# Attention: two steps of the leading scores issued together in four row groups over six PSUM banks

## The chip, the cores and the metric

One core of one Trainium2 chip runs the whole program. The metric is the device time of one execution in microseconds. One execution was also profiled; its span runs from the first instruction to the last.

## The reference, cut to what matters

Four layers act on a tensor x of shape (2, 8, 256, 512) in float32: attention over the last axis, a layer of experts, and two spherical convolutions, each on a group-normalised input and each added to x. The change touches the attention alone:

```python
q = _rope(split_heads(_conv(_mcl(x, Wq, bq), q_conv_w, q_conv_b, 3)))
k = _rope(split_heads(_conv(_mcl(x, Wk, bk), k_conv_w, k_conv_b, 3)))
v = split_heads(_conv(_mcl(x, Wv, bv), v_conv_w, v_conv_b, 3))
qk = jnp.einsum('bceqd,bcekd->bceqk', q, k) / math.sqrt(h)
a = jax.nn.softmax(qk, axis=-1)
o = jnp.einsum('bceqk,bcekd->bceqd', a, v)
```

With b = 2 batches, c = 8 channels, e = 8 heads of d = 32 and 512 positions, that is 128 score matrices of 512 x 512.

## The kernel before

`program` (L1774) runs its stages one after another, each in a block that all engines enter and leave together: `front`, then for each of the two batches `conv_qkv` and `attention`, then `project_mix`, `experts`, and `sphere_conv` twice. So `attention` (L680) runs twice.

Within one attention the planes g = 0 to 15 hold four heads each, one head to a group of 32 partitions. GpSimd rotates a plane (`rotate`, L779): two products, two adds, and a subtraction that leaves the low part; the high part goes to `qk[0]`, the low one to `qk[1]`, both with room for KEPT = 4 planes. Plane 0 is rotated for its first 440 columns in `conv_qkv` and for the rest by VectorE (`rotate_first`, L951), which releases `roped_first`.

The scores are computed twice. First for the maxima: `scores` (L814) multiplies 128 queries of a head by its 512 keys in three terms (high-high, low-high, high-low) into one bank of `ps_a`; `maximum` (L964, L968) has VectorE reduce that bank to one column of `nm`. Then transposed: `keys` (L823) does three terms into a bank of `ps_c`, `below_maximum` (L831) subtracts the maxima as a fourth, and ScalarE takes the exponential (`exponentials`, L900, L908) into `pt`. `values` (L853) and `sums` (L862) multiply `pt` by V and by ones, in four column groups. `turn_values` (L837, L841) and `turn_maxima` (L844, L849) transpose V's plane and the split maxima through a bank of `ps_c`; ScalarE copies them out (L915, L920). `split_maxima` (L970) has VectorE cut a plane's maxima into a high part (L975) and a low one (L977), after the plane's last maximum.

`ps_a` and `ps_c` have RING = 3 banks each, `ps_o` and `ps_r` one each: all eight banks of PSUM. Each engine's order is written out by hand in steps n (TensorE's from L871). A step has two scores for the maxima (j = 0, 1), numbered e = (n + LEAD) * 2 + j, LEAD = 11 steps ahead of the keys: steps -11 to -1 hold scores alone, steps 0 to 116 hold scores and keys, and values or sums join from n = 3 (AV_LAG). A plane is PER_G = 8 steps, so plane 1's scores begin at e = 16, n = -3. Plane 0's values are turned at n = -4 and its maxima at n = -2. Before its two scores, a step waits until the maxima have left the banks of a ring of three:

```python
if scored_at(n, 1) >= RING:
    pe.wait_ge(maxed, scored_at(n, 1) - RING + 1)
```

The order in TensorE's step is: the waits; for each of the three terms k, the scores and the keys of j = 0 and of j = 1; the fourth terms; values or sums; the transposes. In one step the scores and the keys are of different heads, so that from n = 0 on four row groups are at work. VectorE does in each step its two maxima, after a plane's last one the split, and later the reciprocals (L982). SP's queue issues the swaps of rows that the rotation needs (L750), up to two planes ahead.

Of the kernel before, what the change touches and what calls it, by code (L numbers as in the profile page):

```python
# [8 lines left out]
ALU = mybir.AluOpType  # L9
ACT = mybir.ActivationFunctionType  # L10
AX_X = mybir.AxisListType.X

P = 128
# [666 lines left out]
def attention(nc, ctx, b, Q, rope, ad, eye, ahead_of_mix, shared):  # L680
# [41 lines left out]
    def scored_at(n, j):  # L722
        return (n + LEAD) * 2 + j

    turn = {}
    for n in range(-LEAD, STEPS):
        if n >= 0:
# [12 lines left out]
    with nc.Block() as block:  # L740
# [36 lines left out]
        @block.gpsimd  # L777
        def _(pool):
            def rotate(g):  # L779
                src = Q[:, 0:2, g % FH * C + g // FH, 0:W]  # L780
                cos, sin = (rope[:, k:k + 1, :].broadcast_to([P, 2, W]) for k in range(2))
                nc.gpsimd.tensor_tensor(tq[:, :], src, cos, ALU.mult).then_inc(rot, 1)
                pool.wait_ge(swap_in[g % 2], (g // 2 + 1) * 32)
                nc.gpsimd.tensor_tensor(ts[:, g % 2], ts[:, g % 2], sin, ALU.mult).then_inc(rot, 1)
                if g >= KEPT:
                    pool.wait_ge(filled, last_keys(g - KEPT))
                pool.wait_ge(rot, 4 * g - 2)
                nc.gpsimd.tensor_tensor(qk[0][:, g % KEPT], tq[:, :], ts[:, g % 2], ALU.add).then_inc(rot, 1)
                nc.gpsimd.tensor_tensor(tq[:, :], tq[:, :], ts[:, g % 2], ALU.add).then_inc(rot, 1)
                pool.wait_ge(rot, 4 * g)  # L790
                nc.gpsimd.tensor_tensor(qk[1][:, g % KEPT], tq[:, :], qk[0][:, g % KEPT].bitcast(F32), ALU.subtract).then_inc(roped, 1)
                pool.wait_ge(roped, g)

            def divide(g):
                pool.wait_ge(inverted, 2 * g + 2)
                pool.wait_ge(o_copied, g + 1)
                dst = plane(1, g) if kept_in else osb[:, g % 2]
                nc.gpsimd.tensor_tensor(dst, osb[:, g % 2], rsb[:, g % 2], ALU.mult).then_inc(divided, 1)

            nc.gpsimd.memset(ones_r[:, :].bitcast(F32), 1.0).then_inc(set_up, 1)  # L800
            nc.gpsimd.memset(ones[:, :], 1.0).then_inc(set_up, 1)
            nc.gpsimd.memset(nmx[:, :, :, :, :].bitcast(F32), 0.0).then_inc(set_up, 1)
            pool.wait_ge(roped_first, 1)
            for g in range(1, KEPT):
                rotate(g)
            for g in range(NG):
                divide(g)
                if g + KEPT < NG:
                    rotate(g + KEPT)

        @block.tensor
        def _(pe):
            def scores(n, j, k):
                e = scored_at(n, j)  # L814
                g, t, h = e // (4 * WT), e // HPF % WT, e % HPF
                rows = slice(h * DH, (h + 1) * DH)
                a, v = TERMS[k]
                ins = nc.tensor.matmul(ps_a[:, e % RING], qk[a][rows, g % KEPT, 0, t * P:(t + 1) * P], qk[v][rows, g % KEPT, 1],  # L818
                                       start=(k == 0), stop=(k == 2))
                if k == 2:  # L820
                    ins.then_inc(scored, 1)
# [14 lines left out]

            def turn_values(g):  # L837
                e = turn["values", g]
                pe.wait_ge(emptied, e - RING + 1) if e >= RING else None
                for t in range(WT):  # L840
                    ins = nc.tensor.transpose(ps_c[:, e % RING, t * P:(t + 1) * P], plane(2, g)[:, t * P:(t + 1) * P], eye[:, :])  # L841
                ins.then_inc(filled, 1)

            def turn_maxima(g):  # L844
                e = turn["maxima", g]
                pe.wait_ge(split, g + 1)
                pe.wait_ge(emptied, e - RING + 1) if e >= RING else None
                for t in range(WT):
                    ins = nc.tensor.transpose(ps_c[:, e % RING, t * P:(t + 1) * P],  # L849
                                              nmx[:, g % 2, t].bitcast(F32).rearrange("p h d -> p (h d)"), eye[:, :])  # L850
                ins.then_inc(filled, 1)
# [19 lines left out]
            for n in range(-LEAD, STEPS + AV_LAG):  # L871
                ahead = n + LEAD < STEPS
                if ahead:
                    if (n + LEAD) % PER_G == 0:
                        g = (n + LEAD) // PER_G
                        pe.wait_ge(roped if g else roped_first, g or 1)
                    if scored_at(n, 1) >= RING:
                        pe.wait_ge(maxed, scored_at(n, 1) - RING + 1)
                if 0 <= n < STEPS:
                    pe.wait_ge(emptied, max(turn["keys", n, 1] - RING + 1, turn["maxima", n // PER_G] + 1))  # L880
                for k in range(3):
                    for j in range(2):
                        if ahead:
                            scores(n, j, k)
                        if 0 <= n < STEPS:
                            keys(n, j, k)
                if 0 <= n < STEPS:
                    for j in range(2):
                        below_maximum(n, j)
                m = n - AV_LAG  # L890
                if m >= 0:
                    (sums if m % 2 else values)(m // PER_G, m // 2 % WT)
                if n % PER_G == V_AT and 0 <= n // PER_G + 1 < NG:
                    turn_values(n // PER_G + 1)
                if n % PER_G == M_AT and 0 <= n // PER_G + 1 < NG:
                    turn_maxima(n // PER_G + 1)

        @block.scalar
        def _(act):
# [30 lines left out]
            def copy_sums(g):  # L930
# [2 lines left out]
                    act.wait_ge(divided, g - 1)  # L933
                nc.scalar.copy(rsb[:, g % 2], ps_r[:, :]).then_inc(r_copied, 1)  # L934

            for n in range(-LEAD, STEPS + AV_LAG + 1):
                m = n - AV_LAG - 1
                if m >= 0 and m % PER_G == PER_G - 2:
                    copy_products(m // PER_G)
                if m >= 0 and m % PER_G == PER_G - 1:  # L940
                    copy_sums(m // PER_G)
                if 0 <= n < STEPS:
                    exponentials(n)
                if n % PER_G == V_AT and 0 <= n // PER_G + 1 < NG:
                    copy_values(n // PER_G + 1)
                if n % PER_G == M_AT and 0 <= n // PER_G + 1 < NG:
                    copy_maxima(n // PER_G + 1)

        @block.vector
        def _(dve):  # L950
# [13 lines left out]
            def maximum(n, j):  # L964
                e = scored_at(n, j)
                g, t, h = e // (4 * WT), e // HPF % WT, e % HPF
                dve.wait_ge(scored, e + 1)
                nc.vector.tensor_reduce(nm[:, g % 2, t, h:h + 1], ps_a[:, e % RING], AX_X, ALU.max, negate=True).then_inc(maxed, 1)  # L968

            def split_maxima(g):  # L970
                if g >= 2:
# [908 lines left out]
```

## Time and profile before

| what | us |
|---|---|
| median of 3 runs | 2381.22 |
| all runs | 2385.71, 2381.22, 2380.99 |
| the profiled execution's own time | 2378.19 |
| its span | 2376.2 |
| granted TensorE clock over the span, mean | 0.948 |

The profiled execution is 3.03 us below the median. A granted clock of 1.00 is TensorE's 2.4 GHz, 0.50 its 1.2 GHz. Times in rows are microseconds from the span's start unless marked ns; PE is TensorE, PEld its weight loads, DVE VectorE, ACT ScalarE, POOL GpSimd, SP SyncE. "x2" is two instructions merged in a row, and what stands in brackets behind a row is the idle time ahead of it and what ended it. L818 is line 818 of the kernel. TensorE's matmuls are pipelined and their ends modelled, so starts are the better marks.

### The profile page before, as it was taken

The numbers are of one execution on the slowest core, as the hardware profiler recorded it, in microseconds if no ns is written. First come the engines' busy times: TensorE is split into PE (matmuls) and PEld (weight loads), VectorE is DVE, ScalarE is ACT, GpSimd is POOL, SyncE is SP. The second block draws the span as 40 slices with busy tenths as digits, with TensorE's granted clock in tenths as the row PEclk, the third lists the DMA queues.
The fourth block names the chain that finished last, engine by engine and source line by source line (L and its number), as shares of the span: only waits on it lengthen the run. The fifth ranks groups of instructions, "written<-read, shape, count | busy, mean of one in ns | idle before, by whom it ended". The sixth has DMA issues, their size and how long they took to land. (4 is left out here: it accounts for less than half of the span.)

```text
span 2376.2 us, 36070 instructions
## 1 busy us (share of the span) xinstructions
PE 2136.6 (90%) x13392; PEld 1456.0 (61%) x13392; DVE 1387.1 (58%) x2090; ACT 986.1 (42%) x1815; POOL 1050.4 (44%) x700
## 2 busy tenths in 40 slices
PE   4999799999779999989599899999999958984998
PEld 3889544444764444434487787777877836663676
DVE  5444567775456777534344444534445459986995
ACT  2320055555005555533353454444535434523551
POOL 3430647762054777323132232322323338854894
PEclk9999799999878999999799999999999979997999
DMA  9567301110740000324424423334243157726782
GB/s 321 216 239 254 111 28 41 42 41 19 245 140 28 28 28 28 130 89 160 175 97 146 138 98 143 112 113 154 97 146 129 54 151 220 223 81 168 217 221 65
DMA packets 132946, 305.01 MB, mean 128 GB/s; under 512 B 16720, under 2 KB 28368, under 8 KB 124464
## 3 DMA queue, kind: packets, MB, share of 16 engines
q1 hardware_dynamic: 114608, 269.26, 34.5%
q10 hardware_dynamic: 18176, 33.56, 4.1%
q8 instruction: 105, 1.72, 0.3%
q14 instruction: 57, 0.47, 0.1%
HBM read 222.38 MB, written 67.80 MB: 122 GB/s over the span
## 5 line engine op out<-in xcount | busy, mean ns | idle before, releaser
L968 DVE TENSOR_REDUCE at_nm<-at_ps_a 128x1 f32<-128x512 f32 x512 | 326.1, 678 | 177.1 <-PE at_ps_a L818 177.1
L1392 POOL TENSOR_TENSOR ml_ht_low<-ml_hf,ml_ht_high 128x512 fp32r<-128x512 f32 x128 | 166.1, 1298 | 544.4 <-ACT ml_hf L1315 544.4
L1343 DVE TENSOR_TENSOR ml_f_low<-ml_f,ml_f_high 128x512 fp32r<-128x512 f32 x128 | 177.3, 1385 | 389.9 <-ACT ml_f_high L1318 389.9
L908 ACT ACTIVATE at_pt<-at_ps_c 128x512 f32<-128x512 f32 x512 | 277.9, 595 | 230.1 <-PE at_ps_c L835 230.1
L1314 ACT ACTIVATE ml_ht_high<-ml_ps_h,ml_b1t 128x512 fp32r<-128x512 f32 x128 | 88.2, 689 | 377.7 <-PE ml_ps_h L1253 316.9
L1264 PE MATMUL ml_ps_o<-ml_f_high,ml_ht_high 128*128 128x512 f32 x512 | 201.2, 393 | 20.4 <-DVE ml_f_low L1343 10.6
L1253 PE MATMUL ml_ps_h<-ml_xt_high,ml_f_high 128*128 128x512 f32 x512 | 205.5, 401 | 10.4 <-issue 7.0
L1253 PE MATMUL ml_ps_h<-ml_xt_low,ml_f_high 128*128 128x512 f32 x512 | 202.1, 395 | 0.0
L1253 PE MATMUL ml_ps_h<-ml_xt_high,ml_f_low 128*128 128x512 f32 x512 | 202.0, 395 | 0.0
L1264 PE MATMUL ml_ps_o<-ml_f_high,ml_ht_low 128*128 128x512 f32 x512 | 200.0, 391 | 0.0
L1264 PE MATMUL ml_ps_o<-ml_f_low,ml_ht_high 128*128 128x512 f32 x512 | 200.0, 391 | 0.0
L818 PEld LDWEIGHTS at_ps_a<-at_qk_high 32*128 32x128 f32 x512 | 51.3, 193 | 214.9 <-DVE at_nm L968 192.7
L818 PE MATMUL at_ps_a<-at_qk_high 32*128 32x512 f32 x512 | 139.3, 533 | 39.1 <-DVE at_qk_low L962 16.1
L646 PE MATMUL cv_ps_pc<-at_taps,at_pt 128*128 128x96 f32 x1248 | 145.2, 281 | 17.7 <-DMA at_pt<-z_scratch 12.8
L646 PEld LDWEIGHTS cv_ps_pc<-at_taps,at_pt 128*128 128x128 f32 x1248 | 144.9, 198 | 18.8 <-issue 13.7
L858 PE MATMUL at_ps_o<-at_pt,at_v 128*32 128x512 f32 x1024 | 137.8, 611 | 0.0
L866 PE MATMUL at_ps_r<-at_pt,at_ones 128*32 128x512 f32 x1024 | 136.3, 604 | 0.0
L982 DVE RECIPROCAL at_rsb<-at_rsb 128x256 f32<-128x256 f32 x64 | 110.9, 1740 | 41.4 <-ACT at_rsb L934 41.4
L828 PE MATMUL at_ps_c<-at_qk_high 32*128 32x512 f32 x512 | 130.7, 504 | 0.0
L450 PE MATMUL pj_ps_pz<-pj_wt_high,at_qk_high 128*128 128x512 f32 x448 | 115.5, 347 | 13.6 <-POOL at_qk_high L383 12.6
L1348 DVE TENSOR_TENSOR ml_f_low<-ml_f,ml_f_high 128x512 fp32r<-128x512 f32 x128 | 122.0, 953 | 9.2 <-ACT ml_f_high L1306 9.2
L664 DVE TENSOR_TENSOR at_q<-cv_ps_pc,at_cb 128x160 f32 (+1 forms) x312 | 76.8, 315 | 84.0 <-PE cv_ps_pc L646 84.0
(237 smaller groups left out, 5093.2 us busy)
## 6 DMA issues: line engine op xcount, KB each, us to landing
ml_f<-in_L_conv_fc_weight SPq DMA_DIRECT2D x64, 1024.0 KB, 4.9
at_pt<-z_scratch SPq DMA_DIRECT2D x104, 384.0 KB, 3.7
at_ts<-at_q SPq DMA_DIRECT2D x60, 256.0 KB, 2.5
z_scratch<-pj_z SPq DMA_DIRECT2D x32, 384.0 KB, 2.7
sa_xw<-x SPq DMA_DIRECT2D x36, 256.0 KB, 4.5
sb_xw<-x SPq DMA_DIRECT2D x36, 256.0 KB, 4.6
at_q<-in_x SPq DMA_DIRECT2D x32, 256.0 KB, 3.1
x<-at_pt ACTq DMA_DIRECT2D x32, 256.0 KB, 2.5
```

What stands on the lines that cost most here:

```text
L646: ins = nc.tensor.matmul(pc[:, s, j, at:at + TW], Zc[:, z0:z0 + P], T[:, j], start=True, stop=True)
L818: ins = nc.tensor.matmul(ps_a[:, e % RING], qk[a][rows, g % KEPT, 0, t * P:(t + 1) * P], qk[v][rows, g % KEPT, 1], start=(k == 0), stop=(k ...
L828: nc.tensor.matmul(ps_c[:, e % RING], qk[a][rows, g % KEPT, 1, t * P:(t + 1) * P], qk[v][rows, g % KEPT, 0], start=(k == 0), stop=False)
L858: ins = nc.tensor.matmul(ps_o[h * DH:(h + 1) * DH, :], V[:, g % 2, t, h * DH:(h + 1) * DH], pt[:, t, h], start=(t == 0), stop=(t == WT - 1))
L866: ins = nc.tensor.matmul(ps_r[h * DH:(h + 1) * DH, :], ones[:, :], pt[:, t, h], start=(t == 0), stop=(t == WT - 1))
L908: nc.scalar.activation(pt[:, t, h], ps_c[:, e % RING], ACT.Exp).then_inc(emptied, 1)
L968: nc.vector.tensor_reduce(nm[:, g % 2, t, h:h + 1], ps_a[:, e % RING], AX_X, ALU.max, negate=True).then_inc(maxed, 1)
L1253: ins = nc.tensor.matmul(ps_h[:, s % 2], f1p[a][:, s % 2, k * P:(k + 1) * P], xT[x][:, p, k], start=(k == 0 and (a, x) == TERMS[0]), stop= ...
L1264: ins = nc.tensor.matmul(ps_o[:, q], hT[a][:, s % 2, q * P:(q + 1) * P], f2p[w][:, s % 2], start=(s == 0 and (a, w) == TERMS[0]), stop=(s ...
L1343: nc.vector.tensor_tensor(f2p[1][:, s % 2], f2[:, s // CH % 2, s % CH], f2p[0][:, s % 2].bitcast(F32), ALU.subtract).then_inc(f2_low, 1)
L1348: nc.vector.tensor_tensor(f1p[1][:, s % 2], f1[:, s // CH % 2, s % CH], f1p[0][:, s % 2].bitcast(F32), ALU.subtract).then_inc(f1_low, 1)
L1392: nc.gpsimd.tensor_tensor(hT[1][:, s % 2], hf[:, s % 2], hT[0][:, s % 2].bitcast(F32), ALU.subtract).then_inc(h_low, 1)
```

## The change

In steps -11 to -2 the scores of two steps are issued together, at the first of the two: for each term, the four scores of one tile of queries (heads 0 to 3), each in its own row group and bank. They go round six banks, the three of `ps_a` and the three of `ps_c`, by e mod 6 (`score_bank`); from e = 20 (n = -1) on they go round the three of `ps_a` as before. `free_after` says how many maxima must be done before a bank is written again, `last_in` which score is the last in a bank. Step -1 is issued alone and waits by `free_after`. The two transposes of plane 0 and step 0 wait in addition until the last score that used their bank of `ps_c` has left it (scores 15, 16 and 17).

The high part of plane 1 is no longer added by GpSimd: ScalarE copies it from the sum in `tq`, ahead of its loop, and GpSimd's subtraction waits for that copy by the same count.

```diff
--- before.py
+++ after.py
@@ -722,6 +722,19 @@
     def scored_at(n, j):
         return (n + LEAD) * 2 + j
 
+    WIDE = 2 * (LEAD - 1)
+
+    def score_bank(e):
+
+        s = e % (2 * RING) if e < WIDE else e % RING
+        return s, (ps_a if s < RING else ps_c)[:, s % RING]
+
+    last_in, free_after = {}, {}
+    for e in range(2 * WIDE):
+        s = score_bank(e)[0]
+        free_after[e] = last_in.get(s, -1) + 1
+        last_in[s] = e
+
     turn = {}
     for n in range(-LEAD, STEPS):
         if n >= 0:
@@ -785,7 +798,8 @@
                 if g >= KEPT:
                     pool.wait_ge(filled, last_keys(g - KEPT))
                 pool.wait_ge(rot, 4 * g - 2)
-                nc.gpsimd.tensor_tensor(qk[0][:, g % KEPT], tq[:, :], ts[:, g % 2], ALU.add).then_inc(rot, 1)
+                if g > 1:
+                    nc.gpsimd.tensor_tensor(qk[0][:, g % KEPT], tq[:, :], ts[:, g % 2], ALU.add).then_inc(rot, 1)
                 nc.gpsimd.tensor_tensor(tq[:, :], tq[:, :], ts[:, g % 2], ALU.add).then_inc(rot, 1)
                 pool.wait_ge(rot, 4 * g)
                 nc.gpsimd.tensor_tensor(qk[1][:, g % KEPT], tq[:, :], qk[0][:, g % KEPT].bitcast(F32), ALU.subtract).then_inc(roped, 1)
@@ -815,7 +829,7 @@
                 g, t, h = e // (4 * WT), e // HPF % WT, e % HPF
                 rows = slice(h * DH, (h + 1) * DH)
                 a, v = TERMS[k]
-                ins = nc.tensor.matmul(ps_a[:, e % RING], qk[a][rows, g % KEPT, 0, t * P:(t + 1) * P], qk[v][rows, g % KEPT, 1],
+                ins = nc.tensor.matmul(score_bank(e)[1], qk[a][rows, g % KEPT, 0, t * P:(t + 1) * P], qk[v][rows, g % KEPT, 1],
                                        start=(k == 0), stop=(k == 2))
                 if k == 2:
                     ins.then_inc(scored, 1)
@@ -836,7 +850,7 @@
 
             def turn_values(g):
                 e = turn["values", g]
-                pe.wait_ge(emptied, e - RING + 1) if e >= RING else None
+                pe.wait_ge(emptied, e - RING + 1) if e >= RING else pe.wait_ge(maxed, last_in[RING + e] + 1)
                 for t in range(WT):
                     ins = nc.tensor.transpose(ps_c[:, e % RING, t * P:(t + 1) * P], plane(2, g)[:, t * P:(t + 1) * P], eye[:, :])
                 ins.then_inc(filled, 1)
@@ -844,7 +858,7 @@
             def turn_maxima(g):
                 e = turn["maxima", g]
                 pe.wait_ge(split, g + 1)
-                pe.wait_ge(emptied, e - RING + 1) if e >= RING else None
+                pe.wait_ge(emptied, e - RING + 1) if e >= RING else pe.wait_ge(maxed, last_in[RING + e] + 1)
                 for t in range(WT):
                     ins = nc.tensor.transpose(ps_c[:, e % RING, t * P:(t + 1) * P],
                                               nmx[:, g % 2, t].bitcast(F32).rearrange("p h d -> p (h d)"), eye[:, :])
@@ -874,13 +888,23 @@
                     if (n + LEAD) % PER_G == 0:
                         g = (n + LEAD) // PER_G
                         pe.wait_ge(roped if g else roped_first, g or 1)
-                    if scored_at(n, 1) >= RING:
-                        pe.wait_ge(maxed, scored_at(n, 1) - RING + 1)
+                    if n >= -1:
+                        pe.wait_ge(maxed, max(free_after[scored_at(n, j)] for j in range(2)) if scored_at(n, 1) < 2 * WIDE else scored_at(n, 1) - RING + 1)
+                    elif (n + LEAD) % 2 == 0:
+                        free = max(free_after[scored_at(m, j)] for m in (n, n + 1) for j in range(2))
+                        if free:
+                            pe.wait_ge(maxed, free)
+                        for k in range(3):
+                            for m in (n, n + 1):
+                                for j in range(2):
+                                    scores(m, j, k)
+                if n == 0:
+                    pe.wait_ge(maxed, last_in[2 * RING - 1] + 1)
                 if 0 <= n < STEPS:
                     pe.wait_ge(emptied, max(turn["keys", n, 1] - RING + 1, turn["maxima", n // PER_G] + 1))
                 for k in range(3):
                     for j in range(2):
-                        if ahead:
+                        if ahead and n >= -1:
                             scores(n, j, k)
                         if 0 <= n < STEPS:
                             keys(n, j, k)
@@ -933,6 +957,8 @@
                     act.wait_ge(divided, g - 1)
                 nc.scalar.copy(rsb[:, g % 2], ps_r[:, :]).then_inc(r_copied, 1)
 
+            act.wait_ge(rot, 3)
+            nc.scalar.copy(qk[0][:, 1], tq[:, :]).then_inc(rot, 1)
             for n in range(-LEAD, STEPS + AV_LAG + 1):
                 m = n - AV_LAG - 1
                 if m >= 0 and m % PER_G == PER_G - 2:
@@ -965,7 +991,7 @@
                 e = scored_at(n, j)
                 g, t, h = e // (4 * WT), e // HPF % WT, e % HPF
                 dve.wait_ge(scored, e + 1)
-                nc.vector.tensor_reduce(nm[:, g % 2, t, h:h + 1], ps_a[:, e % RING], AX_X, ALU.max, negate=True).then_inc(maxed, 1)
+                nc.vector.tensor_reduce(nm[:, g % 2, t, h:h + 1], score_bank(e)[1], AX_X, ALU.max, negate=True).then_inc(maxed, 1)
 
             def split_maxima(g):
                 if g >= 2:
```

## Rows read from the trace of the kernel before

**Rows 1.** The page: busy us (share of the span) and instructions of each engine.

```profile
PE 2136.6 (90%) x13392; PEld 1456.0 (61%) x13392; DVE 1387.1 (58%) x2090; ACT 986.1 (42%) x1815; POOL 1050.4 (44%) x700
```

**Rows 2.** Windows: start:end, length, busy PE, PEld, DVE, ACT, POOL, granted clock, DMA.

```profile
267.46:294.67 27.21, 20.06 (x74) 10.61 (x75) 14.93 (x24) 2.45 (x3) 26.74 (x12) 0.50 0.16 59
294.67:303.20 8.53, 6.23 (x42) 3.64 (x43) 4.30 (x7) 2.89 (x6) 8.29 (x4) 0.50 0.00 0
303.20:306.90 3.70, 3.67 (x22) 1.43 (x22) 1.40 (x3) 1.46 (x3) 0.00 (x0) 0.50 0.00 0
306.90:600.00 293.10, 286.67 (x2810) 119.05 (x2806) 200.29 (x288) 167.84 (x310) 160.78 (x76) 1.00 0.09 35
```

**Rows 3.** Waits from 267 to 295: who for whom, us, times, longest.

```profile
PEld at_ps_a L818 <- DVE at_nm L968: 13.9, 10, 1.6
DVE at_nm L968 <- PE at_ps_a L818: 12.3, 10, 1.9
```

**Rows 4.** Timeline of the lead's start: start us, us, engine, line, operation.

```profile
267.46 0.32 PEld L818 LDWEIGHTS at_ps_a<-at_qk_high 32*128 32x128 f32 x2 [9.55 <-issue]
...
268.06 0.66 PE L818 MATMUL at_ps_a<-at_qk_high,at_qk_low 32*128 32x512 f32 x2
...
268.48 0.66 PE L818 MATMUL at_ps_a<-at_qk_low,at_qk_high 32*128 32x512 f32 x2
269.22 1.29 DVE L968 TENSOR_REDUCE at_nm<-at_ps_a 128x1 f32<-128x512 f32 x2 [1.88 <-PE at_ps_a L818]
...
269.97 0.29 PEld L818 LDWEIGHTS at_ps_a<-at_qk_high 32*128 32x128 f32 x2 [1.55 <-DVE at_nm L968]
...
271.65 1.29 DVE L968 TENSOR_REDUCE at_nm<-at_ps_a 128x1 f32<-128x512 f32 x2 [1.14 <-PE at_ps_a L818]
```

**Rows 5.** VectorE's maxima from 258 to 309: ns min/median/max.

```profile
L968 DVE TENSOR_REDUCE at_nm<-at_ps_a x32: 678/682/692, 269.2 to 308.7; 128x1 f32<-128x512 f32 x32
```

**Rows 6.** Timeline from the values' transposes to step 0's maximum.

```profile
286.11 1.11 PE L841 MATMUL at_ps_c<-top_eye,at_q 128*128 128x128 f32 x4
...
287.15 0.79 PE L818 MATMUL at_ps_a<-at_qk_high 32*128 32x512 f32 x2
...
287.53 1.21 DVE L975 CAST at_nmx<-at_nm 128x16 fp32r<-128x16 f32 x1
...
292.24 0.79 PE L818 MATMUL at_ps_a<-at_qk_high 32*128 32x512 f32 x2
...
294.67 0.79 PE L818 MATMUL at_ps_a<-at_qk_high 32*128 32x512 f32 x1 [0.78 <-DVE at_nm L968]
...
296.35 1.29 DVE L968 TENSOR_REDUCE at_nm<-at_ps_a 128x1 f32<-128x512 f32 x2 [1.14 <-PE at_ps_a L818]
```

**Rows 7.** The second attention: its first scores, step 0, the clock's rise.

```profile
687.83 0.32 PEld L818 LDWEIGHTS at_ps_a<-at_qk_high 32*128 32x128 f32 x2 [6.86 <-issue]
...
715.04 0.79 PE L818 MATMUL at_ps_a<-at_qk_high 32*128 32x512 f32 x1 [0.78 <-DVE at_nm L968]
...
726.50:727.00 0.50, 0.50 (x8) 0.00 (x0) 0.04 (x1) 0.30 (x1) 0.00 (x0) 0.56 0.00 0
```

**Rows 8.** Timeline: ScalarE's cast and two GpSimd operations of plane 1.

```profile
259.28 0.93 ACT L633 CAST at_qk_high<-at_tq 128x880 fp32r<-128x880 f32 x1 [93.77 <-POOL at_tq L625]
...
276.89 2.34 POOL L791 TENSOR_TENSOR at_qk_low<-at_tq,at_qk_high 128x1024 fp32r<-128x1024 f32 x1
...
286.35 2.36 POOL L789 TENSOR_TENSOR at_tq<-at_tq,at_ts 128x1024 f32<-128x1024 f32 x1
```

**Rows 9.** VectorE's maxima at the low clock and at the high one.

```profile
304.88 1.29 DVE L968 TENSOR_REDUCE at_nm<-at_ps_a 128x1 f32<-128x512 f32 x2 [1.57 <-PE at_ps_a L818]
308.10 1.29 DVE L968 TENSOR_REDUCE at_nm<-at_ps_a 128x1 f32<-128x512 f32 x2 [1.94 <-PE at_ps_a L818]
...
322.07 1.29 DVE L968 TENSOR_REDUCE at_nm<-at_ps_a 128x1 f32<-128x512 f32 x2 [0.84 <-PE at_ps_a L818]
324.21 1.29 DVE L968 TENSOR_REDUCE at_nm<-at_ps_a 128x1 f32<-128x512 f32 x2 [0.85 <-PE at_ps_a L818]
```

## The prediction

> **What bounds the kernel now.** I read the page first: TensorE is busy for 90% of the span [rows 1]. That average says nothing about the edited steps, so I went to the stage. The windows over the first attention [rows 2] show it cut in four: 27.21 us of lead steps (n = -11 to -1, scores only), three steps to 303.2, a short piece to 306.9, and the long rest. In the lead TensorE is busy 20.06 us of 27.21 by a record that counts modelled ends, and its granted clock is 0.50, the 1.2 GHz level; in the rest the clock is 1.00 and TensorE is busy 286.67 of 293.10 us. The waits [rows 3] say why: in the lead TensorE waits for VectorE's maxima and VectorE for TensorE's scores, by turns, while the rest leaves TensorE hardly any gap. So the lead is a loop through two engines, and the rest is TensorE's own stream. Anything saved in the lead moves the rest earlier, unless the rest needs something that has its own clock.
>
> The timeline gives the loop's terms [rows 4]. The first step's weights load at 267.46 and its two maxima start at 269.22; the next step starts at 269.97, its maxima at 271.65. From a step's start to its first maximum is 1.68 us (1.76 in the first step). The two maxima take 1.29 us together and 0.68 alone [rows 5], so a second one adds 0.61. A step starts 0.07 us after the first maximum of the step before has ended (269.22 + 0.68 + 0.07 = 269.97). Hence 1.68 + 0.68 + 0.07 = 2.43 us a step. Eleven of them, two slots of transposes and the first step's extra make up 27.21 us.
>
> **The pairs.** Steps -11 to -2 become five groups of four scores over six banks. A group must find four banks free; two always are, so it waits for the first two maxima of the group before it. Does a group of four take longer than a pair? Step n = 0 runs four row groups at once already, two of scores and two of keys: it starts at 294.67 and its first maximum at 296.35 [rows 6], 1.68 us again. I take 1.68 for a group of four. So one group to the next is 1.68 + 1.29 + 0.07 = 3.04 us where two steps were 4.86. VectorE needs 0.68 + 3 x 0.61 = 2.51 us for four maxima, which fits within 3.04. From the lead's start:
> - groups 2, 3, 4 start at 3.12 (the first latency is 1.76), 6.16 and 9.20 us;
> - the transposes of the values now write a bank of group 4, so they wait for all its maxima: 9.20 + 1.68 + 2.51 + 0.07 = 13.46;
> - the transposes to the next scores: 286.11 to 287.15 [rows 6], 1.04, so group 5 starts at 14.50;
> - its first maximum starts at 16.18. The transposes of the maxima wait for it to end (16.93) and are over by 17.97;
> - step -1 waits for the third maximum of group 5: 16.18 + 0.68 + 1.22 + 0.07 = 18.15;
> - step 0 starts 2.43 later (as 292.24 to 294.67, [rows 6]): 20.58.
>
> Before it was 294.67 - 267.46 = 27.21 [rows 4, 6], so 6.6 us are saved in each attention. The second one's lead runs from 687.83 to 715.04 [rows 7], 27.21 again, and gives the same. Together 13.2 us.
>
> **The row groups, weighed.** The row above says that two and four groups cost alike. The Trainium skill, TensorE: Matmul & The Clock Gate, section "Measured speedup vs the span model", gives 3.07 and not 4 as the measured speedup of fourfold row packing, which speaks against this change. By that rule a term of 0.43 us would grow by 0.13, a group by 0.4, and an attention by 2.0 us (an estimate from that page); the time would be about 2372. The trace speaks for the measured 1.68, and I keep it.
>
> **VectorE's share.** The trace has VectorE waiting for scores 12.3 us in the lead [rows 3], so it isn't the bound, and by my sum it still rests 0.53 us in each group. The Trainium skill, TensorEngine Tiling (Array Packing), section "PSUM Bottleneck", warns that tiling speeds TensorE but not the emptying of PSUM. Were emptying alone the pace, groups would come at 2.51 us; the time would then be 3 us lower than my sum, not higher.
>
> **The wide groups' side costs.** The transposes start on an idle TensorE now, where they followed matmuls before. I count 1.04; the upper end is 0.3 more for the unhidden start, from the 0.29 us of a weight load on an idle engine [rows 4], and the lower end is nothing. The same holds for the second set, which has only 0.18 us of slack: 0.1 is the most I put on it.
>
> **The split of the maxima.** VectorE's small cast took 1.21 us [rows 6], and ended at 288.74, together with GpSimd's add that ran from 286.35 to 288.71 [rows 8]; elsewhere it is 0.18. So it may be held until a GpSimd operation ends. In the new order it starts at 13.35, at most one operation of 2.36 us ahead, then 0.19: 15.9 at the latest, before the maximum at 16.18. Cost zero; if group 5 came earlier than I say, the split would be late next.
>
> **ScalarE takes one cast of g = 1.** GpSimd drops one add of 2.35 us, and waits for a ScalarE copy of 1024 columns instead: 0.93 us for 880 [rows 8], so 1.08. Keys of plane 1 are ready at 279.23 before (276.89 + 2.34 [rows 8]), which is 11.8 from the lead's start; the new order leaves out one slot of 2.42 and puts in 1.08 and two handings over of some 0.07, so 10.6. Group 5, the first that needs them, starts at 14.50. So the edit hides behind the wait for the maxima and is worth nothing here, and if it failed altogether nothing would be late. ScalarE has no work then: its first came after the transposes of the values. Behind its wait stands only that copy of the values, due at about 14.5. GpSimd's next planes take five operations of 2.42 us: plane 2 by 22.7 and plane 3 by 34.8, needed at steps 5 and 13, that is 20.6 + 5 x 2.85 = 34.8 and much later. The swaps on SP's queue wait for planes that come no later than before. Steps 0 and up have the waits they had; the extra one at n = 0 is met by then.
>
> **The clock.** It rose at 306.9, 12.2 us after step 0; in the second attention at about 727, 11.9 after [rows 2, 7]. Both times that is some 3.7 us after the values and sums first join (n = 3, at 303.2) and TensorE has no gaps. In the lead it stayed at 0.50 at 1.29 us of terms in 2.43 (three of 0.43), and in steps 0 to 2 at 1.7 in 2.85. The wide lead has 1.29 in 3.04. So I expect it to rise where the stream closes up, 6.6 us earlier. Its phase may move: a microsecond at the low clock costs 1 - 2.14 / 3.22 = 0.34, from steps of 3.22 and 2.14 us [rows 9], so 3.7 us either way is 1.3 us per attention.
>
> **Sum.** The profiled execution took 2378.19 us; less 13.2 it is 2365.0. The median of the three runs is 3.0 above it, so the forecast is 2381.2 - 13.2 = 2368.0 us. Bounds: 5.6 to 7.0 saved per attention, less or plus 1.3 for the clock, gives 8.6 to 16.6 in all, or 2364.6 to 2372.6; the runs of before spread 4.7 us, nearly all upward. All stages behind start at a block's end, so they shift as a whole. A measurement of this kernel can tell about 0.2%, or 4.8 us, from no change.
>
> **Rivals.**
> - *The clock rises at the old time.* If what lifts it is not the stream, the saved 6.6 us are added to the stretch at the low clock and cost 0.34 each: 2.2 lost, 4.4 kept per attention, 2372.4. For it: only two rises are seen. Against: both follow step 3 alike. 8%.
> - *The clock rises within the lead*, since four row groups now work at once. Steps 0 to 2 would take 2.14 and not 2.85 (2.1 us), the stretch after them save 1.3, and the lead up to 3.5: 6.9 more per attention, 2354. Against: steps 0 to 2 work four groups for a larger share and did not lift it. 5%. [...]
> - *The four scores of a group run one behind another* (slower). Terms follow one another by 0.43 us [rows 4], and three of them leave 0.39 of the latency of 1.68. Then the ninth matmul ends the first score: 9 x 0.43 + 0.39 = 4.26 us instead of 1.68, five times on the path, 12.9 more than forecast: 33.5 against 27.21, or 2393.8. It decides from a latency of 3.0 us (5 x 1.32 = 6.6). Against it stands step 0's 1.68 at four groups. 2%.
> - *The gain is there but taken back*, by a ring that fills elsewhere or a cover that I didn't see, within 0.2%: TensorE is busy 286.67 of 293.10 us in the rest, so little can take it. 6%.
> - The forecast's case, 2368: 79%.
>
> The first two rivals too are faster by over 0.2%. Faster 0.92, the same 0.06, slower 0.02. Range 2361 to 2376: the sum's bounds, the upward spread of the runs, the first rival, and half-way to the second.
>
> **What the profile would show.** Right: lead groups at intervals of 3.04 us, with four maxima each; step 0 some 20.6 us after the first score; four transposes of the values right after the maxima of group 4; the clock up about 12 us after step 0; everything from there shifted by 6.6 and, behind the second attention, by 13.2 us. Wrong: a first latency well over 1.68, group 5 released by ScalarE or GpSimd, VectorE's cast reaching into group 5, or a low-clock stretch behind step 0 other than 12 us.

## The result, and the profile after

The changed kernel took 2367.42 us, the median of 7 runs (2363.78 to 2374.28). The kernel before took 2381.22 in 7 runs (2378.83 to 2386.62). The ratio is 0.994, with a 95% interval of 0.9923 to 0.9958, so the change is a gain of 0.4 to 0.8%. The forecast was 2368.0, within a range of 2361 to 2376.

The page of the changed kernel, for [rows 1]:

```profile
span 2365.6 us, 36072 instructions
...
PE 2121.3 (90%) x13392; PEld 1449.1 (61%) x13392; DVE 1386.7 (59%) x2090; ACT 988.2 (42%) x1817; POOL 1045.6 (44%) x698
```

TensorE's share is still 90%, and its instructions are the same 13392: nothing was taken out, only waits. The windows over the same four pieces of the first attention, for [rows 2]; the columns are the same:

```profile
265.45:285.93 20.48, 12.04 (x74) 6.52 (x75) 15.34 (x24) 3.50 (x4) 19.01 (x9) 0.50 0.14 52
285.93:294.45 8.52, 6.24 (x42) 3.64 (x42) 4.28 (x7) 2.88 (x6) 8.36 (x4) 0.50 0.16 62
294.45:300.70 6.25, 6.21 (x40) 2.82 (x44) 2.07 (x5) 1.69 (x4) 5.38 (x3) 0.50 0.00 0
300.70:590.00 289.30, 285.14 (x2792) 118.01 (x2784) 197.80 (x287) 167.55 (x310) 160.58 (x75) 1.00 0.10 35
```

The lead is 20.48 us long where it was 27.21, and the three steps after it take the same 8.52. The third piece, to the rise of the clock, is 6.25 us and was 3.70.

TensorE's waits in the lead, against [rows 3]:

```profile
PE at_ps_a L832 <- DVE at_nm L994: 2.7, 2, 1.4
PE at_ps_c L855 <- DVE at_nm L994: 2.6, 1, 2.6
PE at_ps_c L832 <- DVE at_nm L994: 1.4, 1, 1.4
PE at_ps_c L863 <- DVE at_nm L994: 0.9, 1, 0.9
```

Three causes stand where one stood, all of them maxima: the ring of banks (the first and the third row), the transposes of the values (2.6 us), those of the maxima (0.9). The timeline of the lead, against [rows 4, 6]; "x3" is three of a group's four in one tensor:

```profile
265.45 0.32 PEld L832 LDWEIGHTS at_ps_a<-at_qk_high 32*128 32x128 f32 x3 [7.61 <-issue]
...
267.22 1.89 DVE L994 TENSOR_REDUCE at_nm<-at_ps_a 128x1 f32<-128x512 f32 x3 [1.88 <-PE at_ps_c L832]
...
268.56 0.29 PEld L832 LDWEIGHTS at_ps_c<-at_qk_high 32*128 32x128 f32 x2 [2.15 <-DVE at_nm L994]
...
271.58 0.28 PEld L832 LDWEIGHTS at_ps_a<-at_qk_high 32*128 32x128 f32 x1 [2.09 <-DVE at_nm L994]
...
274.61 0.29 PEld L832 LDWEIGHTS at_ps_a<-at_qk_high 32*128 32x128 f32 x3 [2.09 <-DVE at_nm L994]
...
276.29 1.89 DVE L994 TENSOR_REDUCE at_nm<-at_ps_a 128x1 f32<-128x512 f32 x3 [0.54 <-PE at_ps_c L832]
...
278.81 1.98 DVE L1001 CAST at_nmx<-at_nm 128x16 fp32r<-128x16 f32 x1
...
278.83 1.11 PE L855 MATMUL at_ps_c<-top_eye,at_q 128*128 128x128 f32 x4 [2.57 <-DVE at_nm L994]
...
279.88 0.79 PE L832 MATMUL at_ps_c<-at_qk_high 32*128 32x512 f32 x2
...
280.83 0.19 DVE L1003 TENSOR_TENSOR at_nmx<-at_nm,at_nmx 128x16 f32<-128x16 f32 x1
280.83 2.39 POOL L802 TENSOR_TENSOR at_qk_high<-at_tq,at_ts 128x1024 fp32r<-128x1024 f32 x1
...
281.56 1.29 DVE L994 TENSOR_REDUCE at_nm<-at_ps_c 128x1 f32<-128x512 f32 x2 [0.54 <-PE at_ps_a L832]
...
283.50 0.79 PE L832 MATMUL at_ps_a<-at_qk_high 32*128 32x512 f32 x2
...
285.93 0.79 PE L832 MATMUL at_ps_a<-at_qk_high 32*128 32x512 f32 x1 [0.78 <-DVE at_nm L994]
```

The first maximum stands at 267.22, 1.77 us after the first weight load. Groups follow at 268.56, 271.58 and 274.61: 3.11, 3.02 and 3.03 us. Three rows carry the rest. The values' transposes (L855) start at 278.83, when the four maxima of group 4 are over. Group 5 follows at 279.88. The split of the maxima is done at 281.02 (L1001, L1003), 0.54 us before the maxima of group 5 begin: its cast took 1.98 us, where 0.18 is usual, its subtraction 0.19. Step -1 starts at 283.50, step 0 at 285.93.

The second attention, its first scores and step 0, against [rows 7]:

```profile
679.37 0.32 PEld L832 LDWEIGHTS at_ps_a<-at_qk_high 32*128 32x128 f32 x3 [7.15 <-issue]
...
699.83 0.79 PE L832 MATMUL at_ps_a<-at_qk_high 32*128 32x512 f32 x1 [0.78 <-DVE at_nm L994]
```

That is 20.46 us. In both attentions the clock rose somewhere in these half microseconds (columns as above; the share at the high level gives the point):

```profile
300.50:301.00 0.50, 0.50 (x8) 0.07 (x7) 0.50 (x2) 0.50 (x2) 0.00 (x0) 0.80 0.00 0
713.50:714.00 0.50, 0.50 (x6) 0.12 (x2) 0.08 (x1) 0.00 (x0) 0.33 (x1) 0.78 0.00 0
```

0.80 and 0.78 are means between 0.50 and 1.00, so it rose at 300.7 and 713.7: 14.8 and 13.9 us after step 0. In the kernel before it was 12.4 and 11.9: there the mean from 307.0 to 307.5 is 0.90, so the first rise was at 307.1, and the second was at 726.9 [rows 7].

**Where the time came from, and where some went.** From the trace of before to this one, the first attention starts 2.0 us earlier (267.46 to 265.45), which the change can't have made. The two leads give 6.7 and 6.8. At the second step 0 the program stands 15.2 us ahead (715.04 to 699.83). At the end it is 10.6 ahead. The last spherical convolution accounts for most of that difference. Its last group of matmuls, before and after (ns, then the first and last start):

```profile
L1748 PE MATMUL sb_ps_z<-sb_xn_high,sb_m_low x228: 387/393/632, 2172.4 to 2369.5; 128*104 128x512 f32 x114
```

```profile
L1774 PE MATMUL sb_ps_z<-sb_xn_high,sb_m_low x228: 387/393/628, 2157.8 to 2358.8; 128*104 128x512 f32 x114
```

They reach from 2172.4 to 2369.5 before, 197.1 us, and from 2157.8 to 2358.8 after, 201.0. The code is the same in both. In the nine profiles of this study the same stretch lies between 197.1 and 201.8 us, with no order by kernel. So one execution against another carries some 4 us that have nothing to do with the change. The median of the runs, 13.8 lower, agrees better with the 13.5 us of the two leads than the two profiles' spans do.

### The profile page after: what moved, and what is told of

Its sections match the earlier page's. It is cut to its first block and busy times, and to the rows that moved or that the text cites. A ratio compares the mean times of both kernels' runs of the same rounds, so it can differ in the third digit from the quotient of the medians.

```text
span 2365.6 us, 36072 instructions
## 1 busy us (share of the span) xinstructions
PE 2121.3 (90%) x13392; PEld 1449.1 (61%) x13392; DVE 1386.7 (59%) x2090; ACT 988.2 (42%) x1817; POOL 1045.6 (44%) x698
## 5 line engine op out<-in xcount | busy, mean ns | idle before, releaser
L994 DVE TENSOR_REDUCE at_nm<-at_ps_a 128x1 f32<-128x512 f32 x494 | 314.5, 678 | 162.3 <-PE at_ps_a L832 156.4
L1279 PE MATMUL ml_ps_h<-ml_xt_high,ml_f_high 128*128 128x512 f32 x512 | 205.0, 400 | 10.6 <-issue 7.1
L832 PE MATMUL at_ps_a<-at_qk_high 32*128 32x512 f32 x494 | 131.8, 526 | 30.1 <-DVE at_qk_low L988 14.5
L450 PE MATMUL pj_ps_pz<-pj_wt_high,at_qk_high 128*128 128x512 f32 x448 | 115.9, 348 | 12.8 <-POOL at_qk_high L383 12.3
```

Source lines behind the costliest of these rows:

```text
L832: ins = nc.tensor.matmul(score_bank(e)[1], qk[a][rows, g % KEPT, 0, t * P:(t + 1) * P], qk[v][rows, g % KEPT, 1], start=(k == 0), stop=(k ...
L994: nc.vector.tensor_reduce(nm[:, g % 2, t, h:h + 1], score_bank(e)[1], AX_X, ALU.max, negate=True).then_inc(maxed, 1)
L1279: ins = nc.tensor.matmul(ps_h[:, s % 2], f1p[a][:, s % 2, k * P:(k + 1) * P], xT[x][:, p, k], start=(k == 0 and (a, x) == TERMS[0]), stop= ...
```

## The experiments

All leads below are from the first weight load of a score to that of step 0, in the first attention; the second agreed to 0.03 us each time.

**1. The cast undone.** GpSimd adds plane 1's high part again.

```diff
-                if g > 1:
+                if True:
                     nc.gpsimd.tensor_tensor(qk[0][:, g % KEPT], tq[:, :], ts[:, g % 2], ALU.add).then_inc(rot, 1)
...
-            act.wait_ge(rot, 3)
-            nc.scalar.copy(qk[0][:, 1], tq[:, :]).then_inc(rot, 1)
```

> The change with its second part undone: GpSimd adds the high part of plane 1 itself again, ScalarE copies nothing ahead. Theory (the cast is worth nothing): step 0 starts 20.5 us after the first score as in the changed kernel, group 5 is still released by VectorE's maxima, since plane 1 is ready at 11.8 us and group 5 starts at 14.4. Rival (the cast carries part of the gain): group 5 waits for GpSimd and step 0 starts over 21 us after the first score. The cast of the split may be held for another length, as GpSimd's operations lie elsewhere; that stays within 0.3 us of step 0.

Measured: the lead is 20.85 us (20.86 in the second attention), 0.37 more than with the cast, and more than the 0.3 allowed for; one execution took 2367.39. So the cast is worth something, which the forecast denied, and the rival's reason isn't the right one either: group 5 waited for the transposes as before. The timeline of this run between group 4 and the maxima of group 5:

```profile
279.88 2.34 POOL L795 TENSOR_TENSOR at_tq<-at_q,at_rope 128x1024 f32<-128x1024 f32 x1
...
281.36 0.90 DVE L999 CAST at_nmx<-at_nm 128x16 fp32r<-128x16 f32 x1
...
282.18 2.36 POOL L797 TENSOR_TENSOR at_ts<-at_ts,at_rope 128x1024 f32<-128x1024 f32 x1
282.30 2.29 DVE L1001 TENSOR_TENSOR at_nmx<-at_nm,at_nmx 128x16 f32<-128x16 f32 x1
...
284.50 1.27 DVE L992 TENSOR_REDUCE at_nm<-at_ps_c 128x1 f32<-128x512 f32 x2
```

VectorE's cast of 16 columns (L999) ends at 282.26, with GpSimd's product of 279.88 to 282.22. The subtraction behind it (L1001), 0.19 us elsewhere, takes 2.29 and ends at 284.59, with GpSimd's next product of 282.18 to 284.54. Both operations were held, one after the other, and the first maximum of group 5 (284.50) stood behind them. What decides whether the second is held shows in the rows: here GpSimd's next product was under way at 282.18, before the subtraction could start. In the changed kernel GpSimd's next operation (L802) has to wait for the product ahead of it, starts at 280.83 together with the subtraction, and the subtraction took 0.19. The kernel before is of this second kind too:

```profile
L977 DVE TENSOR_TENSOR at_nmx<-at_nm,at_nmx x32: 186/189/192, 288.8 to 989.1; 128x16 f32<-128x16 f32 x32
```

None of its 32 subtractions was held, so its trace could not warn of this.

**2. Groups of four over four banks.**

```diff
-        s = e % (2 * RING) if e < WIDE else e % RING
-        return s, (ps_a if s < RING else ps_c)[:, s % RING]
+        s = e % 4 if e < WIDE else e % RING
+        return s, ps_a[:, s] if s < RING else ps_c[:, 2]
...
-                pe.wait_ge(emptied, e - RING + 1) if e >= RING else pe.wait_ge(maxed, last_in[RING + e] + 1)
+                pe.wait_ge(emptied, e - RING + 1) if e >= RING else None
...
-                    pe.wait_ge(maxed, last_in[2 * RING - 1] + 1)
+                    pe.wait_ge(maxed, last_in[RING] + 1)
```

The line with `emptied` changes in this way in `turn_values` and in `turn_maxima`: the transposes no longer share a bank with the scores.

> Groups of four scores as in the change, but over four banks (the three of ps_a and the third of ps_c) instead of six, so that a group waits for all four maxima of the one before; the transposes no longer share a bank with the scores. Theory (the gain is first the wait for banks: latency plus the maxima that must be over): groups come at 1.68 + 2.51 + 0.07 = 4.26 us, not 3.04, and step 0 starts at about 23.2 us. Rival (the four row groups make the gain, banks matter little): groups stay near 3.04 and step 0 starts at 20.5 or before.

Measured: groups 4.22 us apart in the middle of the lead, and a lead of 24.36 us. From this run's timeline, the first score of groups 2, 3 and 5, the held subtraction and step 0:

```profile
269.40 0.80 PE L832 MATMUL at_ps_a<-at_qk_high 32*128 32x512 f32 x3 [2.62 <-DVE at_nm L994]
...
273.62 0.80 PE L832 MATMUL at_ps_a<-at_qk_high 32*128 32x512 f32 x3 [2.57 <-DVE at_nm L994]
...
282.15 0.80 PE L832 MATMUL at_ps_a<-at_qk_high 32*128 32x512 f32 x3 [1.62 <-DVE at_nm L994]
...
282.91 2.28 DVE L1003 TENSOR_TENSOR at_nmx<-at_nm,at_nmx 128x16 f32<-128x16 f32 x1
...
289.46 0.79 PE L832 MATMUL at_ps_a<-at_qk_high 32*128 32x512 f32 x1 [0.78 <-DVE at_nm L994]
```

The period is as the first theory has it. The lead is 1.2 us longer than the 23.2 expected, and the row of L1003 says why: the subtraction was held for 2.28 us again, until 285.19, when group 5's maxima had been due at 283.8. Groups of four with four banks thus save 2.9 us of the 6.7 in each lead. The one execution took 2384.55 us, no less than the kernel before in the runs beside it (median 2383.1). Its profile is 4.3 us ahead of that of before when the matmuls of `project_mix` begin (1029.1 against 1033.4) and 1.7 behind when the last group of the last spherical convolution does (2174.1 against 2172.4), so it lost the gain in stages that the edit doesn't touch. Why is not shown; a single execution can't price this version.

**3. Six banks without groups of four.**

```diff
-                    elif (n + LEAD) % 2 == 0:
-                        free = max(free_after[scored_at(m, j)] for m in (n, n + 1) for j in range(2))
+                    else:
+                        free = max(free_after[scored_at(n, j)] for j in range(2))
                         if free:
                             pe.wait_ge(maxed, free)
-                        for k in range(3):
-                            for m in (n, n + 1):
-                                for j in range(2):
-                                    scores(m, j, k)
...
-                        if ahead and n >= -1:
+                        if ahead:
```

> Six banks, but no groups of four: each lead step issues its two scores alone, as before the change. Theory (the ring of three was the bound, four row groups are not needed): a step comes every 1.3 us (three terms of 0.43, two maxima of 0.61), the transposes of the values come at about 12 us and step 0 at 19.2 to 19.9 us, at least as early as the changed kernel's 20.5. Rival (four row groups are what saves): steps come at 2.43 us or little less and step 0 starts beyond 24 us. On the clock: if a stream without gaps lifts it, it rises within these first 12 us, and the kernel ends several us before the changed one; if two row groups are too little, it stays at 0.50 until after step 3.

Measured: a lead of 19.62 us (19.65), 0.86 less than the changed kernel's. Four executions gave a median of 2367.09 and a ratio of 0.9936 (0.9913 to 0.996). So issuing four scores together is not what saves; the banks are. Its timeline:

```profile
265.95 0.81 PE L832 MATMUL at_ps_a<-at_qk_high 32*128 32x512 f32 x3 [7.05 <-DVE at_qk_low L984]
...
265.97 0.79 PE L832 MATMUL at_ps_c<-at_qk_high 32*128 32x512 f32 x1
...
271.42 0.80 PE L832 MATMUL at_ps_c<-at_qk_high 32*128 32x512 f32 x2
...
272.61 0.79 PE L832 MATMUL at_ps_a<-at_qk_high 32*128 32x512 f32 x2
...
277.39 0.71 PEld L855 LDWEIGHTS at_ps_c<-top_eye,at_q 128*128 128x128 f32 x4 [2.66 <-DVE at_nm L990]
...
278.98 2.28 DVE L999 TENSOR_TENSOR at_nmx<-at_nm,at_nmx 128x16 f32<-128x16 f32 x1
...
281.18 1.27 DVE L990 TENSOR_REDUCE at_nm<-at_ps_c 128x1 f32<-128x512 f32 x2
...
285.54 0.79 PE L832 MATMUL at_ps_a<-at_qk_high 32*128 32x512 f32 x1 [0.78 <-DVE at_nm L990]
```

Steps come 1.19 us apart (271.42, 272.61), which is the pace of two maxima: VectorE is the bound here and no longer waits in between. The first two rows show that the run is not quite free of four row groups: steps -11 and -10 both found their banks free, and the first terms of all four scores started within 0.02 us, although step -10's stand behind step -11's third term in the program. It shortened nothing, as VectorE's first maximum came 1.76 us after the first weight load, as before, and VectorE had work from then on; from step -9 on the first terms start in pairs. The values' transposes come at 277.39, 11.5 us after the first score. Here too the split's subtraction was held (278.98, 2.28 us), and the maxima of step -3 start only at 281.18. The windows of the first 8.6 us answer the question of the clock:

```profile
265.90:274.50 8.60, 8.40 (x46) 5.90 (x48) 6.82 (x12) 1.04 (x1) 7.37 (x4) 0.50 0.16 61
```

TensorE is busy 8.40 of 8.60 us, and the clock stays at 0.50. A stream with hardly a gap, four row groups wide in its first two steps and issued in pairs after them, did not lift it.

**4. The values' transposes ahead of the lead.**

```diff
                 e = turn["values", g]
-                pe.wait_ge(emptied, e - RING + 1) if e >= RING else pe.wait_ge(maxed, last_in[RING + e] + 1)
+                pe.wait_ge(emptied, e - RING + 1) if e >= RING else None
...
             pe.wait_ge(set_up, 3)
+            turn_values(0)
+            pe.wait_ge(emptied, 1)
...
-                if n % PER_G == V_AT and 0 <= n // PER_G + 1 < NG:
+                if n >= 0 and n % PER_G == V_AT and n // PER_G + 1 < NG:
                     turn_values(n // PER_G + 1)
...
+            copy_values(0)
             act.wait_ge(rot, 3)
```

ScalarE's copy of these values moves in the same way (`copy_values`, of which only the new call is shown).

> The change with the four transposes of plane 0's values issued before the first score, and copied out by ScalarE at once, so that TensorE no longer waits for all maxima of group 4. Theory (that wait is on the path, and behind it VectorE's cast is held by GpSimd): group 5 starts at 12.2 us instead of 14.4, but the cast ends only at about 15.4, so that the maxima of group 5 start at 15.6 and step 0 starts at about 20.0. Rival (only the wait for group 4's maxima counts): step 0 starts at 18.3. Either way under 1% of the time: 1 to 4 us for both attentions.

Measured: a lead of 19.84 us, against about 20.0; four executions had a median of 2362.91, a ratio of 0.9918 (0.9898 to 0.9938). From its timeline, the early transposes, group 5, the cast and the first maximum of group 5:

```profile
263.19 0.71 PEld L855 LDWEIGHTS at_ps_c<-top_eye,at_q 128*128 128x128 f32 x4 [4.95 <-POOL at_nmx L816]
...
278.59 0.79 PE L832 MATMUL at_ps_c<-at_qk_high 32*128 32x512 f32 x2 [1.46 <-DVE at_nm L997]
...
279.68 1.98 DVE L1004 CAST at_nmx<-at_nm 128x16 fp32r<-128x16 f32 x1
...
281.80 1.28 DVE L997 TENSOR_REDUCE at_nm<-at_ps_c 128x1 f32<-128x512 f32 x2
```

The transposes stand in the time in which TensorE waits for the rotation. Group 5 starts at 278.59, 12.3 us after the first score, 2.1 earlier than in the changed kernel. Only 0.64 of that reaches step 0: the cast is held for 1.98 us and the maxima of group 5 wait until 281.80. The split, which had half a microsecond of slack, is next on the path. Its subtraction was not held: as in the changed kernel, GpSimd's add (L802) started only with it.

**5. The cast undone, and GpSimd kept quiet during the split.**

```diff
             for g in range(1, KEPT):
+                if g == 2:
+                    pool.wait_ge(split, 1)
                 rotate(g)
```

> GpSimd adds the high part of plane 1 itself again, as in the run with the cast undone, and in addition waits, before it rotates plane 2, until the first split of the maxima is over. Theory (each of the split's two operations on VectorE is held until a GpSimd operation ends, and that is why undoing the cast cost 0.37 us): both operations take about 0.2 us, the split is over by 13.8 us, and step 0 starts at 20.5 us again instead of 20.85. Rival (plane 1's later readiness is the cause): step 0 stays at 20.85.

Measured: a lead of 20.48 us in both attentions; one execution took 2366.74. The split's two operations (ns):

```profile
L1001 DVE CAST at_nmx<-at_nm x1: 182/182/182, 278.0 to 278.0; 128x16 fp32r<-128x16 f32 x1
L1003 DVE TENSOR_TENSOR at_nmx<-at_nm,at_nmx x1: 188/188/188, 278.3 to 278.3; 128x16 f32<-128x16 f32 x1
```

0.18 and 0.19 us, and the 0.37 us of experiment 1 are gone although plane 1 is as late as there. What the cast on ScalarE had bought was that GpSimd's operations stood at other moments.

**6. The early transposes with the quiet GpSimd.** The edits of experiments 4 and 5 on the changed kernel, with the cast kept.

> The change with the early transposes of the values, and GpSimd waiting for the first split before it rotates plane 2. Theory (behind the transposes' wait the held split was next on the path): group 5 starts at 12.3 us, its maxima at 14.0 instead of 15.5, step 0 at 18.3 us instead of 19.84, some 3 us less for both attentions. Rival (GpSimd's pause makes plane 2 or 3 late, or the split isn't what bounds): step 0 stays near 19.8, or TensorE waits for GpSimd after step 4.

Measured: a lead of 18.29 us in both. That is the 18.3 expected. GpSimd paused for 3.35 us, and TensorE never waited for it afterwards, so the pause cost nothing. Four executions had a median of 2365.43, a ratio of 0.9915 (0.989 to 0.9941); that is 2.5 above experiment 4's median, where 3 us less were expected, and either difference is less than these runs tell apart.

**7. Pairs over six banks, the early transposes and the quiet GpSimd.** The edits of experiments 3, 4 and 5, with the cast kept.

> No groups of four: the lead steps issue their two scores alone over six banks; with the early transposes of the values and GpSimd waiting for the first split. Theory (banks, transposes and the held split were the bounds one after another, and plane 1 is the next): step -3 could start at 9.6 us but waits for plane 1 until 10.7; its maxima start at 12.4, step 0 at 16.8 us against 20.48 in the changed kernel, so 7 us less than that for both attentions, a ratio to the kernel before of about 0.991. Rival (four row groups save something that pairs lose): step 0 at 18.3 or later. The clock stays at 0.50 through the lead, as it did with pairs over six banks.

Measured: a lead of 16.69 us in both attentions. Five executions had a median of 2361.07 (2359.31 to 2365.29), a ratio of 0.9907 (0.9888 to 0.9925). From its timeline, step -3, the split's cast, the first maximum of step -3 and step 0:

```profile
276.39 0.79 PE L834 MATMUL at_ps_c<-at_qk_high 32*128 32x512 f32 x2 [1.10 <-POOL at_qk_low L805]
...
277.22 0.18 DVE L1002 CAST at_nmx<-at_nm 128x16 fp32r<-128x16 f32 x1
...
278.08 1.29 DVE L995 TENSOR_REDUCE at_nm<-at_ps_c 128x1 f32<-128x512 f32 x2 [0.46 <-PE at_ps_a L834]
...
282.44 0.79 PE L834 MATMUL at_ps_a<-at_qk_high 32*128 32x512 f32 x1 [0.78 <-DVE at_nm L995]
```

Step -3 starts at 276.39 where GpSimd's subtraction of plane 1 ends, 10.6 us after the first score; this is the first lead in which the rotation, and with it the ScalarE cast, is on the path. The split takes 0.18 and the maxima start at 278.08. This version beats both kernels by its median: 6.4 us less than the changed kernel, whose two leads are 7.6 us longer. Its interval and the changed kernel's just touch (0.9925 and 0.9923).

## Why the prediction was right, and where it was not

**The pairs: right.** Groups at 3.11, 3.02 and 3.03 us were forecast as 3.12, 3.04 and 3.04; step 0 at 20.48 and 20.46 as 20.58. Each wait on the chain was the one named: two maxima for a group, all four for the values' transposes, one for the maxima's, three for step -1. A group of four did take the latency of a pair: 274.61 to 276.29 is 1.68 us. The Trainium skill's figure of 3.07 of 4 for fourfold row packing (TensorE: Matmul & The Clock Gate, "Measured speedup vs the span model") would, by the forecast's estimate, have put 0.4 us into each group; nothing of it is seen here. VectorE's pace of 2.51 us was not the bound in the changed kernel, as expected from the trace. In experiment 3 it was: 1.19 us a step is what the maxima take. The Trainium skill, TensorEngine Tiling (Array Packing), "PSUM Bottleneck", warns of such a bound, after a faster TensorE; here the emptying of the banks became the pace through more banks, with the scores issued in pairs.

**Why it saved: not fully seen.** The forecast took the groups of four as the change's means and priced them rightly, but it didn't ask what six banks alone would do. Experiments 2 and 3 part the two: four row groups with four banks give 2.9 us, six banks with pairs give 7.6, both together 6.7. Issuing four scores at once makes a group wait until two maxima are over and leaves VectorE 0.54 us idle each time; pairs don't. How much of the 2.9 us is the fourth bank's is open, as no run has pairs over four banks. By the forecast's own terms such a step would wait for both maxima of the step two before, (1.68 + 1.29 + 0.07) / 2 = 1.52 us a step against 2.11 in experiment 2; by this estimate the fourth bank alone would give more than groups of four make of it.

**The split of the maxima: the step that failed.** The forecast said that the split is held by at most one GpSimd operation, is over by 15.9 us at the latest, and costs nothing. In the changed kernel it was over at 15.6 and cost nothing, but partly by luck: had GpSimd's next operation been one that could start at once, as in experiment 1, the subtraction would have been held as well. But the bound was wrong: the cast can be held by one operation and the subtraction by the next. It was over at 16.6 us in experiment 1 and at 20.1 in experiment 2, where it lay on the path with 0.4 and 1.2 us. With it fell "the edit is worth nothing here" on the cast: undoing it costs 0.37 us per attention, not through the readiness of plane 1 but through the moment at which GpSimd's operations end. Experiment 5 shows it by taking away only the overlap. The Trainium skill, SBUF — State Buffer, section "SBUF: two separate sides", states both halves: the port pair that VectorE and GpSimd share is locked for a whole instruction, by a VectorE operation of a two-port mode or, against a GpSimd operation that reads SBUF, by one with two SBUF inputs. The trace agrees in length, 2.0 us for the cast of one input and 2.29 for the subtraction of two; in which mode the cast ran no row shows. The prediction had the cast's row alone to go by.

**The clock: right in kind, 2 to 3 us off.** It stayed at 0.50 through the lead and rose after step 3, but 14.8 and 13.9 us after step 0 and not 12; another length than 12 was one of the forecast's own signs of being wrong. Against the 12.4 and 11.9 of before, at 0.34 a microsecond, that is 0.8 and 0.7 us lost, within the 1.3 allowed for. Over all nine profiles, by windows of one microsecond, the rise lies between 11.9 and 15.1 us after step 0, and differs by up to 3.2 us between the two attentions of one execution, so the later rise can't be laid to the change; what sets it is not shown. The rival that it would rise at its old time (some 39.5 us after the first score) is out: it rose at 35.2 and 34.3. So is the rise within the lead. The reason given, "where the stream closes up", is too simple: in experiment 3 TensorE was busy for 8.4 of 8.6 us and nothing rose. What separates the stretch after step 3 was not isolated; it has four row groups and the values' and sums' matmuls besides.

**The other rivals.** Four scores one behind another would have shown a first latency of 4.26 us; it is 1.68. Nothing after step 0 took the gain back: from 300.7 to 590 TensorE is busy 285.14 of 289.30 us, and the program stood 15.2 us ahead at the second step 0.

**The sum.** 13.2 us forecast; 13.5 in the two leads, less 1.5 by the clock, is 12.0; and 13.8 between the medians. That the median fell within 0.6 us of the forecast is in part luck: the runs of one kernel spread over some 8 to 10 us.

## What to carry to other kernels

When two engines take turns over a ring of buffers, write the loop as latency plus the releases that must be over, and ask first what more buffers do alone; widening the batch is only worth it if it shortens that loop. Banks that a later phase needs are free in the phase before it, at the price of a full drain at the handing over: move what causes the drain into a time when the engine waits anyway. A tiny VectorE operation beside a busy GpSimd can cost up to a whole GpSimd operation, each time anew (0.83 to 2.00 us for the cast and 2.28 for the subtraction here, while the maxima, which read PSUM, stayed at 0.68 [rows 5]); look at the mean and the largest duration of small operations, and let GpSimd pause there if its own work has slack.

## What the runs showed of the hardware that was not expected

- A VectorE subtraction of 16 columns with both inputs in SBUF was held until a running GpSimd operation ended, as its one-input cast was: 2.28 us instead of 0.19. With GpSimd pausing, 0.19. It was held in experiments 1, 2 and 3, where GpSimd's next operation had started some 0.1 us ahead of it, and not in the changed kernel and experiment 4, where both started together.
- 8.4 us of matmuls in 8.6, the scores of 32 rows issued in pairs, left the granted clock at 0.50.
- With their banks free, the scores of two steps started within 0.02 us in four row groups although the program issues the second step's behind the first's three terms (experiment 3, 265.95 and 265.97).
